# The first two projection units of a transformer layer as plain blocks by quarters of the tokens, with zero matmuls ahead of them

**Profile.** How to read it: one execution, slowest core, us unless ns; L and a number is a source line. 1 busy time by engine, 2 the same in 40 slices (tenths; PEclk the granted TensorE clock), 3 DMA queues, 4 the chain that set the end, 5 groups by cost and what they waited for, 6 DMA issues and landing times.

```text
span 2484.8 us, 36146 instructions; the slowest of 8 cores (2478.6 to 2484.8 us)
## 1 busy us (share of the span) xinstructions
PE 2433.3 (98%) x11875; PEld 1129.2 (45%) x11875; DVE 1699.3 (68%) x2181; ACT 998.1 (40%) x1536; POOL 94.2 (4%) x161
## 2 busy tenths in 40 slices
PE   4999999999999999999999999999999999999998
PEld 2444444444444444444444444444444444444444
DVE  6767658757765688777655556686677457777775
ACT  5333457324444444442212234662344444444321
POOL 0000000000001100000000000000000110000000
PEclk9999999999999999999999999999999999999999
DMA  6344238442257564228762222674422652222574
GB/s 207 128 147 159 91 88 184 139 169 102 106 119 132 153 173 167 85 90 312 234 229 85 85 85 85 136 154 177 145 85 98 153 140 85 90 89 105 192 244 164
DMA packets 163523, 348.61 MB, mean 140 GB/s; under 512 B 90802, under 2 KB 123616, under 8 KB 132880
## 3 DMA queue, kind: packets, MB, share of 16 engines
q1 hardware_dynamic: 140640, 186.67, 24.7%
q0 software_dynamic: 22064, 155.45, 20.7%
q10 hardware_dynamic: 640, 4.19, 0.6%
HBM read 194.24 MB, written 61.87 MB: 103 GB/s over the span
## 4 chain that ended last, share of the span: by engine, by line
PE 96%; DVE 1%; ACT 1%; issue 1%; DMA 1%; DVEq 0%; ACTq 0%; SPq 0%
PE pq L709 49%; PE pb L709 45%; PE pb L791 1%; PE pq L814 1%; DMA X<-xop 0%; PE pb L829 0%; ACT xn_b L1419 0%; DMA xbuf<-x 0%; DVE wdf L867 0%; ACT raw L1243 0%; DVE bn L1160 0%; ACT attn L1389 0%; PE pq L829 0%; DVE bn L1133 0%; ACT stdt L1414 0%
## 5 line engine op out<-in xcount | busy, mean ns | idle before, releaser
L709 PE MATMUL pq<-X,wdf 128*128 128x512 bf16 x2880 | 644.1, 379 | 2.3 <-DMA X<-xop 2.3
L709 PE MATMUL pb<-X,wdf 128*128 128x512 bf16 x2560 | 574.7, 379 | 2.3 <-ACT snap L1283 2.3
L709 PEld LDWEIGHTS pq<-X,wdf 128*128 128x128 bf16 x2880 | 280.9, 98 | 338.6 <-issue 3.2
L709 PEld LDWEIGHTS pb<-X,wdf 128*128 128x128 bf16 x2560 | 247.6, 98 | 290.6 <-issue 4.4
L888 DVE TENSOR_TENSOR wdf<-raw 128x3072 bf16<-128x3072 bf16 (+2 forms) x184 | 341.5, 1856 | 20.0 <-DMA raw<-wq 7.6
L1243 ACT ACTIVATE raw<-raw,zp_t 128x1024 bf16<-128x1024 bf16 (+2 forms) x240 | 284.2, 1228 | 60.6 <-DVE wdf L867 60.3
L709 PE MATMUL pb<-X,raw 128*128 128x512 bf16 x1216 | 278.1, 379 | 0.6 <-ACT raw L1243 0.6
L867 DVE TENSOR_TENSOR wdf<-raw 128x2048 bf16<-128x2048 bf16 (+2 forms) x184 | 237.1, 1288 | 0.0
L709 PE MATMUL pq<-act,wdf 128*128 128x512 bf16 x1056 | 233.1, 379 | 0.0
L709 PE MATMUL pq<-X,raw 128*128 128x512 bf16 x960 | 219.8, 381 | 3.5 <-DVE X L1218 3.5
L1283 ACT ACTIVATE snap<-pq 128x512 f32<-128x512 f32 x84 | 50.2, 597 | 414.2 <-PE pq L709 374.7
(11 more groups left out here) (162 smaller groups left out, 2152.7 us busy)
## 6 DMA issues: line engine op xcount, KB each, us to landing
raw<-wg POOLq DMA_DIRECT2D x44, 1024.0 KB, 5.0
raw<-wu POOLq DMA_DIRECT2D x44, 1024.0 KB, 5.0
raw<-wd POOLq DMA_DIRECT2D x16, 1536.0 KB, 8.5
raw<-wd POOLq DMA_DIRECT2D x16, 1280.0 KB, 7.3
raw<-wq SPq DMA_DIRECT2D x16, 1024.0 KB, 6.1
raw<-wk SPq DMA_DIRECT2D x16, 1024.0 KB, 5.2
raw<-wv SPq DMA_DIRECT2D x16, 1024.0 KB, 5.1
raw<-wo SPq DMA_DIRECT2D x16, 1024.0 KB, 5.2
```

The costliest lines, as they stand in the source:

```text
L709: ins = e.matmul(bank_f(un) if bank is None else bank[banks(un)], weights(un, k, j), operand(un, name, j), start=(first and j == 0), stop= ...
```

**Timings so far.**

| What | before |
| --- | --- |
| Timed executions | 2486.2, 2626.1 and 2996.27 us (median 2626.1) |
| Profiled execution | 2486.67 us, span 2484.8 us |
| Spans of the eight cores | 2478.6 to 2484.8 us |
| Granted TensorE clock, mean | 0.999 to 1.000 on every core |
| Busy: TensorE matmul | 2433.3 us (98%) |
| Busy: VectorE, ScalarE | 1699.3 us (68%), 998.1 us (40%) |
| Chain that ended last | TensorE 96%, VectorE 1%, ScalarE 1%, issue 1%, DMA 1% |

**Reference program.**

```python
xn = _layernorm(x, axis=-1)                       # x: (2, 8192, 2048) float32
# attention: heads of one token attend to each other
q = rope(xn @ Wq.T); k = rope(xn @ Wk.T); v = xn @ Wv.T
scores = jnp.einsum('bshd,bstd->bsht', q, k) / sqrt(128)
attn = jnp.einsum('bsht,bstd->bshd', softmax(scores), v)
# feed-forward: W = (wq - 128) * scale, hidden size 5632
gate = silu(_qlinear(xn, wq_gate, s_gate))
up = _qlinear(xn, wq_up, s_up)
x = x + attn @ Wo.T + _qlinear(gate * up, wq_down, s_down)
```

**Modification.** The first two units of chunk 0 (query columns 0 to 511) leave the list of Strassen units. They are computed as plain products, in four quarters of 256 tokens (two tiles each), and a quarter may start as soon as its two tiles are transposed. Their matmuls stand between the transposes of the next tiles. Their results lie in the four PSUM banks `pb4` to `pb7`; ScalarE evicts the first unit's quarters and VectorE the second's. The rows come in plain order, a whole tile per transfer, all on SyncE's queue, with the two weight tiles behind the second and third. The token sums are made in two halves of the columns. TensorE multiplies zeros, 34 matmuls of 512 columns ahead of the first tile and 14 between the first two. ScalarE runs one square root ahead of the first tile.

```diff
@@ tensor_program
+        def turn(i):
+            for h in range(2):
+                e.wait_ge(a_xn, 2 * i + h + 1)
+                if i >= 2:
+                    if h == 0:
+                        e.wait_ge(a_xnt, i - 1)
+                    else:
+                        e.wait_ge(v_xnt, i - 1)
...
+        def early(q, n, b):
+            if n == 0 and b == 0:
+                e.wait_ge(a_xnt, 2 * q + 2)
+                e.wait_ge(v_xnt, 2 * q + 2)
+            if q == 0 and b == 0:
+                e.wait_ge(s_er[n], 16)
+            if q == 1 and n == 1 and b == 0:
+
+                e.wait_ge(a_scl, 1)
+            if q >= 2 and b == 0:
+                if n == 0:
+                    e.wait_ge(a_qe, q - 1)
+                else:
+                    e.wait_ge(v_ce, q - 1)
+            for half in range(2):
+                for j in range(8):
+                    o = ((2 * b + half) * 8 + j) * 128
+                    ins = e.matmul(early_bank(n, q, b), ERAW[n][:, o:o + 128], quarter(q, half, j),
+                                   start=(half == 0 and j == 0), stop=(half == 1 and j == 7), skip_group_check=True)
+            ins.then_inc(p_cl, 1)
...
+        def idle(n):
+            for _ in range(n):
+                ins = e.matmul(pS[:, 0:512], zeros[:, 0:128], zeros[:], start=True, stop=True, skip_group_check=True)
+            ins.then_inc(p_idle, 1)
+
+        e.wait_ge(v_zero, 1)
+        idle(34)
         e.wait_ge(v_const, 4)
...
+                turn(0)
+                idle(14)
                 e.wait_ge(s_scl, 48)
...
+                turn(1)
+                for q in range(4):
+                    early(q, 0, 0)
+                    early(q, 0, 1)
+                    if q < 3:
+                        turn(2 * q + 2)
+                    early(q, 1, 0)
+                    if q < 3:
+                        turn(2 * q + 3)
+                    early(q, 1, 1)
+            for k in range(EARLY if c == 0 else 0, PER):
+                unit(nth(c, k))
@@ sync_program
             if c == 0:
+
                 for k in range(8):
-                    issue_x(e, k, 0)
-                load_raw(UNITS[base])
-                load_raw(UNITS[base + 1])
-                load_ahead(0)
+                    e.dma_start(xbuf[k][:], dx[128 * k:128 * k + 128, :]).then_inc(s_x[k], 16)
+                    if k in (1, 2):
+                        e.dma_start(ERAW[k - 1][:], DW[0][FIRSTS[k - 1].pr]).then_inc(s_er[k - 1], 16)
@@ vector_program
+            def evict_early(q):
+                e.wait_ge(p_cl, 4 * q + 4)
+                e.tensor_copy(early_dst(1, q, 0), by8(early_bank(1, q, 0)))
+                e.tensor_copy(early_dst(1, q, 1), by8(early_bank(1, q, 1))).then_inc(v_ce, 1)
...
                 for i in range(8):
                     stats(i)
-                    if i >= 2:
-                        evict_xnt(i - 2)
+                    if i % 2 == 0 and i >= 2:
+                        evict_xnt(i - 1)
                     scale(i)
...
+                    if i % 2 == 1:
+                        evict_xnt(i - 1)
+                    elif i >= 4:
+                        evict_early(i // 2 - 2)
+
+                e.wait_ge(a_xnt, 6)
+                e.wait_ge(v_xnt, 6)
+                for name in (SB, SA, DAB):
+                    x_sum(name, 0)
                 evict_xnt(7)
+                for name in (S2, S1):
+                    x_sum(name, 0)
+                evict_early(2)
                 e.wait_ge(a_xnt, 8)
                 e.wait_ge(v_xnt, 8)
...
+                for name in (SB, SA, DAB):
+                    x_sum(name, 1)
                 diffs(UNITS[0], 0)
                 diffs(UNITS[0], 1)
...
+                for name in (S2, S1):
+                    x_sum(name, 1)
+                evict_early(3)
@@ scalar_program
+                e.activation(root_t[:], eps_t[:], AF.Sqrt, bias=eps_t[:])
...
+            def evict_early(q):
+                e.wait_ge(p_cl, 4 * q + 2)
+                e.activation(early_dst(0, q, 0), by8(early_bank(0, q, 0)), AF.Copy)
+                e.activation(early_dst(0, q, 1), by8(early_bank(0, q, 1)), AF.Copy).then_inc(a_qe, 1)
...
+                    if i % 2 == 1 and i >= 3:
+                        evict_early(i // 2 - 1)
                     e.wait_ge(v_nmr, n + 1)
...
-                    if i >= 1:
+                    if i % 2 == 1:
                         evict_xnt(i - 1)
-                evict_xnt(7)
...
+                        evict_xnt(i)
+                evict_early(3)
```

More of the change, by code:

```diff
@@ L51, in __init__ @@
         self.u = u
+        self.k = -1
         self.i = i
@@ L55, in __init__ @@
         self.mat = self.pr = self.g = self.j = self.op = 0
+EARLY = 2
 def schedule():
@@ L61, in schedule @@
     ct = 0
+    early = []
     def unit(kind, c, nj):
@@ L65, in unit @@
         n[kind] += 1
-        units.append(un)
+        if len(early) < EARLY:
+            early.append(un)
+        else:
+            units.append(un)
         return un
@@ L87, in schedule @@
                 ct += 1
-    return units
+    for un in units:
+        un.k = (un.u + EARLY) % ((len(units) + EARLY) // NCH)
+    return early, units
 def build_program():
@@ L138, in build_program @@
     TX = at("TX", [128, 8192], BF16, 104 * KB)
+    zeros = at("zeros", [128, 512], BF16, 160 * KB)
+    ERAW = [at("raw", [128, 4096], BF16, o * KB) for o in (178, 188)]
     xpre = at("xpre", [128, 2048], F32, 188 * KB)
@@ L192, in build_program @@
     eps_t = ata("eps_t", [128, 1], F32, 16)
+    root_t = ata("root_t", [128, 1], F32, 16)
     bn6 = ata("bn6", [128, 96], F32, 384)
@@ L241, in build_program @@
     v_const = sem("v_const")
+    v_zero = sem("v_zero")
+    p_idle = sem("p_idle")
     v_bn = sem("v_bn")
@@ L254, in build_program @@
     p_prod = sem("p_prod")
+    s_er = [sem(f"s_er{k}") for k in range(2)]
+    p_cl = sem("p_cl")
+    v_ce = sem("v_ce")
     v_df = sem("v_df")
@@ L280, in build_program, with chunk, nth @@
     DW = [dwq, dwk, dwv]
-    UNITS = schedule()
-    PER = len(UNITS) // NCH
+    FIRSTS, UNITS = schedule()
+    PER = (len(UNITS) + EARLY) // NCH
+    def chunk(c):
+        return c * PER - EARLY
+    def nth(c, k):
+        return UNITS[chunk(c) + k]
     GU0 = 24
@@ L313, in banks @@
     def banks(un):
-        return 1 if GU0 <= un.u - un.c * PER < WO0 else un.u % 2
+        return 1 if GU0 <= un.k < WO0 else un.u % 2
     def bank_f(un):
-        return pb7[:].bitcast(F32) if GU0 <= un.u - un.c * PER < WO0 else p3
+        return pb7[:].bitcast(F32) if GU0 <= un.k < WO0 else p3
     def before(un):
@@ L329, in step @@
     def step(un, n):
-        r = un.u - un.c * PER - GU0
+        r = un.k - GU0
         if not 0 <= r < len(POINTS) or n not in POINTS[r]:
@@ L362, in loads @@
     def loads(un):
-        k = un.u - un.c * PER
+        k = un.k
         if un.ct < 0:
-            return un.c * 16 + (k // 2 + 1 if k < GU0 else GU0 // 2 + (k - WO0) // 2 + 1)
+            return un.c * 16 - 1 + (k // 2 + 1 if k < GU0 else GU0 // 2 + (k - WO0) // 2 + 1)
         return un.c * len(EIGHT) // 2 + EIGHT.index(k) // 2 + 1
@@ L419, in by8, with quarter, early_bank, early_dst @@
         return ap.rearrange("p (g i) -> p g i", i=8)
-    def issue_x(e, k, half):
-        rows = TILES[k] * 128 + 64 * half
-        e.dma_start(xbuf[k][64 * half:64 * half + 64, :], dx[rows:rows + 64, :]).then_inc(s_x[k], 16)
+    def quarter(q, half, j):
+        t = X7 if (half == 0) == (q < 2) else TX
+        o = (XP[X1A] if half == 0 else XP[X2B]) * 4096 if t is X7 else half * 4096
+        o += j * 512 + q % 2 * 256
+        return t[:, o:o + 256]
+    EB = [pb4, pb5, pb6, pb7]
+    def early_bank(n, q, b):
+        return EB[(EARLY * q + n) % 4][:].bitcast(F32)[:, b * 256:(b + 1) * 256]
+    def early_dst(n, q, b):
+        un = FIRSTS[n]
+        return qkv_dst(un, b, q // 2)[:, q % 2 * 32:q % 2 * 32 + 32, :]
     def sync_program(e):
@@ L428, in load_raw @@
             u = un.u
-            k = u - un.c * PER
+            k = un.k
             if u >= 2:
@@ L444, in load_ahead @@
         def load_ahead(i):
-            rows = CH + TILES[i] * 128
+            rows = CH + i * 128
+            if i == 0:
+                e.wait_ge(p_cl, 16)
             e.wait_ge(s_pst, 16 * i)
@@ L450, in store_ahead @@
             e.wait_ge(a_pn, i + 1)
[L451 removed]
+            e.dma_start(xns[i * 128:(i + 1) * 128, :], xpre_n[:]).then_inc(s_pst, 16)
         def turn_rows(c, n):
@@ L457, in turn_rows @@
             col = 1024 * (name[0] == "2") + 512 * (n % 2)
-            e.wait_ge(p_prod, 7 * (c * PER + FA0 + 10 + n))
+            e.wait_ge(p_prod, 7 * (chunk(c) + FA0 + 10 + n))
             if n > 0:
@@ L473, in turn_v @@
             if b == 0:
-                last = UNITS[c * PER + GU0 - 1]
+                last = nth(c, GU0 - 1)
                 e.wait_ge(a_qe, 2 * last.i + 2)
@@ L515, in load_last @@
             else:
-                e.wait_ge(p_prod, 7 * (un.c * PER + FZ0))
```

(154 more changed lines are left out.)

14 lines of the change are left out of this document (removed).

**After the run.** The edit hardly moved the run time (-0.45%).

The changed kernel takes 2476.3 us (median of six executions, 2472.73 to 2513.71; the kernel before beside it 2487.1). The ratio is 0.9955, with a 95% interval of 0.9943 to 0.9966: about 11 us faster. The profiled execution took 2475.75 us, with a span of 2474.2 us.

A forecast was written before the change was run, and what follows sets the result against it. TensorE was taken to bound nearly the whole kernel, busy 2433 of 2484.8 us, except the start. Unit 2 starting at 62 instead of 79.80 us, 18 us earlier, gave 2469 us against the profiled 2486.67, range 2458 to 2483.

The forecast's parts named there:

- The loop by pairs of tiles: Start of the kernel: about 10.5 us from one odd tile's transposes to the next, against 8.4 before.
- the forecast 32: Tile loop: rows and two early weight tiles, 10 MB on one queue, delay tile 3 to some 32 us.
- Units 0 and 1 cost more on TensorE: Plain products in the tile loop: 256 matmuls of half the columns at 0.113 us, 29 us instead of 25.
- What the forecast put behind the last transposes: After tile 7's transposes at about 53: rest of third quarter 1.8 us, fourth 7.2, unit 2 at 62.
- The token sums lie under the fourth quarter: Before unit 2: VectorE does that unit's sums under the fourth quarter of the plain products; no separate time given.
- Everything behind that is unchanged: From unit 2 to the end: nothing changes, so the gain is unit 2's earlier start, 18 us.
- The slow side: Strongest rival, tile loop: short matmuls cost 0.317 us each, 81 us; unit 2 at 114, time 2521 us; no own chance.

**Why the prediction was right about the start and 7 us too high in the gain.**

The main cause of the measured gain: TensorE computes the first two units' plain products while the eight tiles are normalized, a time in which it only transposed before. The first Strassen unit (unit 2) starts 18.1 us earlier (mean of the cores), and when the same plain products were put behind the tile loop it started 0.4 us later than in the kernel before, and that run took 1.0023 times the time of the kernel before. On the slowest cores, the tile loop's transposes end 5.65 us later than before (53.23 against 47.58 us), but only 8.56 us instead of 32.22 lie between them and unit 2. Of the 18.1 us, 12.1 reached the ends of the cores; 3.3 of the 6.0 lost are accounted for by one square root.

- **The loop by pairs of tiles.** Forecast: 10.5 us a pair, tile 7 transposed at about 53 us, the first Strassen unit at 62. Measured: 9.7 us, 52.62 and 61.79. The terms held, and two of them account for the 0.8 us: three bursts of 16 matmuls at 0.109 us (0.113 estimated), and two copies of 0.37 us that overlap (together at most 1.2 us estimated). That 61.79 is so close to 62 is in part luck: tile 3 was transposed at 33.20, 1.2 us later than the forecast 32, and the two pairs behind it were 0.8 us shorter each.
- **Units 0 and 1 cost more on TensorE, and it does not matter.** Right: 256 short matmuls at 0.109 us are 28 us instead of some 25, and most of them lie in a loop that was not TensorE's. What the forecast put behind the last transposes, 9.0 us, took 9.2 (52.62 to 61.79).
- **The token sums lie under the fourth quarter.** Right in the effect: unit 2 follows the last short matmul, 60.92 to 61.79 us, without a wait. VectorE makes the last two sums only at 63.5 to 65.8 us, under unit 2's first products.
- **"Everything behind that is unchanged, so the change is worth what it moves unit 2."** This is the step that failed. The second chunk's eight tiles are normalized ahead during the first sixteen units of the list. With two units taken off its head, those sixteen are units 2 to 17, and the last two of them make v, where ScalarE computes exponentials. The last root now stands in front of the first copy of the second of them: ScalarE waits 3.08 us for VectorE's statistics, loads a table for 1.28 us, takes the root, and loads the exponential's table for another 1.28 us; TensorE waits 2.68 us for the scores' exponential. The unit's lead, which is how much earlier it starts than in the kernel before, falls by 3.5 us on every core. One unit on, 2.85 us of this remain on six cores; on the two others, where the granted clock fell behind the wait and 16 matmuls took 5.30 us instead of 3.62, the loss has grown to 4.54 us. With that root alone left out the lead falls by 0.0 us on every core, and the kernel took 0.9932 of the time before (0.9914 to 0.9951) against 0.9955 (0.9943 to 0.9966).
- **What the diff showed.** The condition on the first sixteen units stands in the full diff, beside the two units taken off the list: `c == 0 and k < 16`, where `k` counts the chunk's units, became `u < 16`, where `u` counts the shortened list. And the trace before had no root among exponentials. I read the units as moved and did not ask what else counts them. The Trainium skill, page "ScalarE: Activation LUTs", section "Table sets: the hidden batching unit", says that an exponential and a square root belong to different table sets, that a change between them costs a load each way, and that calls should be grouped by set. The two loads in the trace agree with it. At 1.28 us each they are shorter than the about 2.7 us that the section gives for one, and the next activation starts 0.01 to 0.02 us behind a load.
- **The rest.** Late rows for the second chunk take 0 to 3 us of the lead by core, 0.7 net on the mean: the four cores that waited 2.9 to 3.6 us for rows lost 1.8 to 3.1 us, the others nothing. With the rows issued ahead of the weights no core waited or lost any there, but the time of the slowest core did not move by more than the noise (0.9951). Some 2 us more go behind unit 19, from 14.1 of lead to 12.1, at different places on different cores and between executions. The largest piece, 6.1 us at unit 30 on core 7, is a wait of TensorE of 4.65 us for a transfer of v, with slow matmuls behind it at the lower clock. Why the transfer was late, and the cause of the other pieces, stay open.
- **The slow side.** The danger named was that the short matmuls cost 0.317 us, as the first ones of the kernel before did. That price was read from matmuls of 512 columns, and the short ones have 256. Some 16 to 24 of the 256, behind a wait of 3.05 us, were slow, at 0.21 us; the others took 0.109.

**What to carry to other kernels.**

Work that an engine can do while it waits for another engine's loop is worth the part of it that fits into the wait, less what it lengthens the loop, even in a form that costs that engine more. When steps are taken off the head of a list, look for everything that counts along the list: side work tied to "the first sixteen" moves into the next stage and meets its tables, queues and waits. A lead should be followed unit by unit to the end, core by core; the loss that is the same on all cores is the one with a cause to find.

**What the runs showed of the hardware that was not expected.**

Forty-eight matmuls of zeros do not keep TensorE at its higher clock through the wait that follows them. In the changed kernel the transposes behind them run at 0.61 us for 8. Then comes a wait of 3.05 us; the first 8 short matmuls behind it still come in 0.87 us, the next two groups of 8 take 1.68 and 1.70 us, and the granted clock of 20 to 30 us is 0.83. On all eight cores the granted clock falls between 20 and 25 us.

The same wait does not have the same effect on every core. Behind the square root in front of unit 17's first copy TensorE waits 2.68 or 2.69 us on all eight cores of the four kernels that have it. The granted clock falls there on two cores of the changed kernel, on five where the second chunk's rows were issued ahead of the weights, on five where the plain products stood behind the tile loop, and on seven where the zeros were left out. Where it falls, the next 16 matmuls take 4.9 to 5.4 us, elsewhere 3.6 or 3.7. With that root left out there is no such wait, and the clock falls on no core there.

Without the zeros the granted clock reads 1.00 from 10 to 30 us although the transposes there take twice as long (2.14 us for 16), as it does in the kernel before: early in a run the rate is read from the durations, not from that column.
